# Idle products on TensorE in both layers of a graph network, and the edge counts taken from the one-hots on TensorE

## The chip, the core and the metric

The kernel is one launch on one core of a Trainium2 chip. The metric is the time of one execution on the device in microseconds (us). It was run three times; the median counts. All engines of a core run their own instruction streams and meet only through semaphores: TensorE (PE), VectorE (DVE), ScalarE (ACT), GpSimd (POOL) and SyncE (SP).

## What is computed

A graph of 6250 nodes (128 features) and 200,000 edges, sorted by their target node. Two layers run one after the other:

```python
# layer 0
ef  = relu(edge_attr @ We1 + be1) @ We2 + be2        # per edge, 64 -> 128 -> 128
ef  = ef * sigmoid(edge_weight @ Wt + bt)
msg = relu(concat([h[src], ef]) @ Wn1 + bn1) @ Wn2 + bn2
x   = x + (segment_sum(msg, dst) + h)                # h = relu(layernorm(x))
# layer 1
h   = relu(layernorm(x))
agg = segment_sum(h[src], dst)
x   = x + relu(relu((h + agg) @ W1 + b1) @ W2 + b2)
```

The kernel sums before it multiplies by Wn2, so that the bias bn2 has to be added once for each edge of a node. For that, layer 0 also needs the number of edges of each node.

## The kernel before

**Tiles.** Edges are cut into blocks of 512 (four tiles of 128, TB = 4), two blocks are a pair, four pairs (RING = 4, u = 0 to 3) a body. There are 196 pairs and 49 bodies. For one tile, GpSimd gathers 128 rows of a table in HBM with one indirect DMA (`gather_block`), so a pair has eight gathers and a body 32.

**Layer 0.** TensorE's part of one pair is `pair_step`, in this order: `hidden_products` of pair i (We1), `message_products` of pair i-2 (the half of Wn1 that meets the edge features), `aggregate` of pair i-3, `count_early`, and `edge_products` of pair i (We2). A product of 32-bit operands takes two passes over the array, so that 8 products of the code are 16 in the trace. `aggregate` multiplies the messages by one-hots (edge by node of a window of 64 nodes), eight products, and then, for the edge counts, a column of ones by `hot_sum`. `hot_sum` is made on VectorE by `sum_hots` (a reduction over the four tiles), and `hot_summed` tells TensorE of it. The last product of `aggregate` raises `agg_mm`. `count_early` builds, with TensorE, tables of how often a source occurs among the edges of a few target nodes. Its one-hots come from VectorE (`window_hots`), in two halves which are each made anew only when TensorE has used them (`c_hot`, `c_hot_free`); a dense window takes two or three visits.

VectorE's part of a pair is `window_hots`, `messages` (adds the gathered rows to the product), `add_sums` (adds the sums to `acc`, waits for `agg_mm`), `pair_hots0` (the one-hots), `sum_hots` and `weigh` (edge features by their weight, waits for `ef_mm` of `edge_products`).

GpSimd's part is `gather_body`. Ahead of the first four gathers of a pair it waits for `ef_mm` of the pair before, ahead of the second four for `agg_mm` of two pairs before. So the gathers are held back until TensorE has come so far.

**Layer 1.** The table now holds each row as three bf16 parts. TensorE's `sum_rows` multiplies a pair's gathered rows by `hot1` (24 products of 64 columns), and raises `slot1_free`, for which the gathers of the pair four later wait. VectorE makes `hot1` of a pair when it has added the sums of the pair before. Dense windows are not gathered: their count tables, stored in layer 0 or built now (`count_late`), are multiplied by the nodes in `row_sums`, 49 products of 32-bit operands, 98 in the trace. A step k of the loop over `NSTEP` has eight pairs, twelve `count_late` and three `row_sums` (`own_rows`, and `stored_rows` twice).

**What sets the order.** Each engine runs its stream in the order of the code; waits on semaphores tie them. Layer 0 is unrolled, layer 1 runs in loops.

**Buffers.** `hot` (one-hots of two pairs) also lends its memory to `hot1`, to one of the two `lefts`, and to two short rows at the start.

## Time and profile before

| | us |
|---|---|
| median of 3 runs | 3646.17 |
| fastest and slowest run | 3644.92, 3647.67 |
| span of the profiled execution | 3603.9 |

The profiled execution has only its span listed (from its first to its last instruction), no total of its own. The median of the runs is 42.3 us more than the span; what lies around the span is counted as these 42.3 us.

Busy shares of the span: PE 74%, weight loads 45%, DVE 54%, ACT 28%, POOL 58%. Layer 0's steady part runs from about 109 to 2440 us, layer 1's pairs from about 2676 to 3547 us. In a row of the timeline the columns are: start, length, engine, line, operation, tiles, shapes, count, and in brackets the idle time of the engine ahead of it and what ended that. `remote` stands where the profile has no instruction that ended just before the wait did, `issue` where it shows no semaphore at all. The starts of products are records of their issue; when their semaphores reach another engine is read from what that engine does.

### The profile page before, as it was taken

To read this page: it belongs to the slowest core of one execution; us is meant where nothing else is said; L and a number is where in the kernel's file an instruction comes from. 1 tells how busy PE (TensorE), PEld (TensorE's weight loads), DVE (VectorE), ACT (ScalarE), POOL (GpSimd) and SP (SyncE) were. 2 spreads that over 40 slices of the span, in tenths; PEclk is the share of its full clock that TensorE was granted. 3 is DMA by queue.
4 is the path that set the end of the run, shared out by engine and by line. 5 is a ranking of instruction groups with operands and counts; after the bars stand their busy time and mean duration, and the time that the engine had idled before them with its cause. 6 is when DMAs were issued, how large, how long until landed. Compare 5 with 4: busy or idle time off the path is not lost.

```text
span 3603.9 us, 51709 instructions
## 1 busy us (share of the span) xinstructions
PE 2652.8 (74%) x14584; PEld 1610.3 (45%) x14585; DVE 1962.6 (54%) x4063; ACT 1009.1 (28%) x1000; POOL 2098.5 (58%) x2125
## 2 busy tenths in 40 slices
PE   4687788877877778778877788785645766766766
PEld 3344444444444444444444444343332545544544
DVE  8665566655656566656655566665673333233333
ACT  3233333333333333333333333232231111111112
POOL 6566666666666666666666665555254555555552
PEclk8788888888888888878888888887875777877777
DMA  6444444444433343444344343333122434334332
GB/s 196 113 127 134 127 127 136 125 130 128 126 121 125 123 124 122 123 125 124 120 122 128 120 128 115 120 117 96 32 101 83 132 118 129 122 95 128 101 114 61
DMA packets 229418, 426.82 MB, mean 118 GB/s; under 512 B 82703, under 2 KB 141584, under 8 KB 229072
## 3 DMA queue, kind: packets, MB, share of 16 engines
q0 software_dynamic: 74752, 153.23, 16.3%
q1 hardware_dynamic: 103152, 177.42, 15.0%
q10 hardware_dynamic: 51266, 93.34, 7.4%
q8 instruction: 97, 1.59, 0.2%
q14 instruction: 151, 1.24, 0.1%
HBM read 364.35 MB, written 59.43 MB: 118 GB/s over the span
## 4 chain that ended last, share of the span: by engine, by line
PE 39%; issue 20%; DVE 17%; another core or an unknown queue 12%; DVEq 10%; SPq 1%; DMA 1%; ACT 0%; POOL 0%; ACTq 0%
PE ps L925 9%; PE ps L836 8%; PE ps L795 8%; DVE nodes L1185 5%; PE ps L804 5%; PE ps L815 4%; PE ps L787 3%; DVEq L1119 3%; DVEq L1165 2%; DVE hot L1140 2%; DVE acc L1127 1%; DVE arena L1185 1%; DVEq L1182 1%; PE ps L915 1%
## 5 line engine op out<-in xcount | busy, mean ns | idle before, releaser
L537 POOL DMA_INDIRECT big<-table,idx x2080 | 2032.9, 977 | 1375.8 <-issue 587.6
L836 PE MATMUL ps<-nodes 128*128 128x500 bf16 x1280 | 448.5, 469 | 335.8 <-DVE nodes L1185 180.3
L795 PE MATMUL ps<-arena,we 128*128 128x512 f32 x784 | 511.9, 784 | 29.7 <-issue 12.2
L640 ACT ACTIVATE big<-big 128x1024 f32<-128x1024 f32 x196 | 207.2, 1057 | 1074.3 <-DVE big L1134 917.5
L815 PE MATMUL ps<-hot,big 128*128 128x64 f32 x3136 | 395.9, 275 | 112.8 <-issue 86.0
L1185 DVE TENSOR_SCALAR nodes<-iota_k,win_off,nodes 128x500 bf16<-128x500 f16 x1280 | 453.7, 407 | 0.0
L815 PEld LDWEIGHTS ps<-hot,big 128*128 128x128 f32 x3136 | 381.6, 195 | 107.0 <-issue 104.6
L1182 DVE TENSOR_TENSOR nodes<-iota_b,nodes 128x384 bf16<-128x384 f16 (+1 forms) x492 | 245.4, 499 | 266.8 <-remote 174.8
L1134 DVE TENSOR_TENSOR big<-ps,big 128x1024 f32<-128x1024 f32 x196 | 239.3, 1221 | 244.2 <-issue 242.6
L836 PEld LDWEIGHTS ps<-nodes 128*128 128x128 bf16 x1280 | 106.3, 106 | 573.6 <-DVE nodes L1185 271.1
L630 ACT ACTIVATE arena<-ps,cols 128x1024 f32<-128x1024 f32 x196 | 218.5, 1115 | 418.7 <-PE ps L787 229.2
L719 ACT ACTIVATE arena<-ps 128x490 f32<-128x490 f32 x96 | 100.0, 1041 | 784.1 <-PE ps L839 601.4
L1127 DVE TENSOR_TENSOR acc<-ps,acc 128x128 f32 x392 | 113.9, 291 | 299.1 <-remote 250.3
L925 PE MATMUL ps<-acc,nodes 128*128 128x120 f32 x1568 | 225.1, 300 | 67.1 <-issue 60.6
L836 PE MATMUL ps<-arena 128*128 128x500 bf16 x384 | 167.5, 545 | 141.0 <-DVE arena L1185 114.4
L663 ACT ACTIVATE arena<-ps 128x490 f32<-128x490 f32 x192 | 199.1, 1037 | 236.8 <-remote 219.2
L1182 DVE TENSOR_TENSOR arena<-iota_b,arena 128x256 bf16<-128x256 f16 x192 | 80.9, 422 | 325.4 <-PE ps L836 178.9
L795 PEld LDWEIGHTS ps<-arena,we 128*128 128x128 f32 x784 | 172.9, 245 | 174.5 <-issue 169.4
L787 PE MATMUL ps<-arena,we 64*128 64x512 f32 x784 | 232.5, 669 | 22.7 <-DMA win_row<-win_d 18.2
L925 PEld LDWEIGHTS ps<-acc,nodes 128*128 128x128 f32 x1568 | 210.6, 215 | 77.6 <-issue 77.5
L635 ACT ACTIVATE arena<-arena,cols 128x1024 f32<-128x1024 f32 x196 | 240.9, 1229 | 0.0
L804 PEld LDWEIGHTS ps<-wn1b,ef 128*128 128x128 f32 x1568 | 187.2, 194 | 91.1 <-issue 91.1
(147 smaller groups left out, 2534.2 us busy)
## 6 DMA issues: line engine op xcount, KB each, us to landing
arena<-in_ew SPq DMA_DIRECT2D x196, 512.0 KB
arena<-in_ea SPq DMA_DIRECT2D x196, 256.0 KB
counts_d<-arena ACTq DMA_DIRECT2D x192, 245.0 KB
acc<-counts_d ACTq DMA_DIRECT2D x15, 2940.0 KB
big<-table,idx POOLq DMA_INDIRECT x2080
table<-big SPq DMA_DIRECT2D x7, 672.0 KB, 3.0
idx<-in_src SPq DMA_DIRECT2D x260, 4.0 KB
xs<-in_x SPq DMA_DIRECT2D x7, 448.0 KB, 5.5
```

The lines of the kernel that those rows point to most:

```text
L537: pool.indirect_dma_start(to(u, q, t), None, table, bass.IndirectOffsetOnAxis(ap=idx[:, u, at:at + 1], axis=0))\
L630: act.activation(hid[:, :, :].rearrange("p q c -> p (q c)"), p_hid2, ACT.Relu, bias=be1_c).then_inc(hid_made, 2)
L635: act.activation(v, v, ACT.Sigmoid, bias=bt_c, scale=wt_c).then_inc(tw_made, 2)
L787: pe.matmul(p_hid[q], we1[k, :], ea_s[k, u, :], start=True, stop=True).then_inc(hid_mm, 1)
L795: pe.matmul(p_ef[q], we2[:, :], hid[:, q, :], start=True, stop=True).then_inc(ef_mm, 1)
L804: i = pe.matmul(p_pre[q][:, t * D:(t + 1) * D], efs[m][:, q, t * P:(t + 1) * P], wn1b[:, :], start=True, stop=True)
L815: pe.matmul(p_agg[:, q, 0, :], msg[:, m, q, t, :], hot_f[:, m, q, t, :], start=(t == 0), stop=(t == TB - 1))
L836: m = pe.matmul(to, hots[:, t, :], keys[:, t, :], start=False, stop=True, skip_group_check=True)
L925: m = pe.matmul(to, nodes[:, a, :], sums[:, :, a, :], start=(a == 0), stop=(a == NT - 1))
L1134: dve.tensor_tensor(msg[:, u % 2, :, :, :].rearrange("p q t d -> p (q t d)"), p_pre2, rows[:, u, :, :, :].rearrange("p q t d -> p (q t d)" ...
L1182: dve.tensor_tensor(hots[:, h * half:h * half + n, :], iota_v.to_broadcast([P, n, P]), half_src.to_broadcast([P, n, P]), ALU.is_equal)
L1185: m = dve.tensor_scalar(keys[:, h * half + t, :], iota_k[:, :], win_off[:, bass.ds(win, 1)], key[:, h * n + t:NTILE + VP][:, bass.ds(at, 1 ...
```

## The change

1. `idle_products(to, count)` is new: products of two constant tiles (`iota_b`, 128x128 f16, as weights, and `iota_k`, 500 columns f16) into a bank whose content nobody reads. In layer 0, `FILL0` = 4 of them stand at the head of `hidden_products`, into the bank that the hidden products then overwrite, ahead of the wait for `ea_loaded`. In layer 1, `FILL1` = 3 of them stand at the head of `sum_rows`, ahead of its waits, and 3 behind it, into a bank of their own.
2. `sum_hots`, `hot_sum` and `hot_summed` are gone from VectorE. TensorE multiplies the ones by each of the four tiles of one-hots, four products that add up, where it had one. `agg_mm` comes with the last of the four.
3. `hot1` has memory of its own, and `lefts[1]` and the two short rows of the start lie elsewhere.

```diff
+FILL0 = 4
+FILL1 = 3
...
         lefts = [a[:, 0:GT * D].rearrange("p (t d) -> p t d", t=GT) for a in
-                 (ef[:, :, :].rearrange("p q c -> p (q c)"), hot_words.bitcast(F32))]
+                 (ef[:, :, :].rearrange("p q c -> p (q c)"), arena[:, sum(sizes):sum(sizes) + 2 * BLK])]
...
-        hot_sum = sb("hot_sum", [P, 2, 2, W], F32R)
-        cand_row, span_row = hot_words[0:1, 0:NB].bitcast(F32), hot_words[0:1, NB:2 * NB].bitcast(I32)
-        hot1 = hot[:, 0, 0, :, :].rearrange("p t w -> p (t w)").bitcast(BF16).rearrange("p (q t w) -> p q t w", q=2, t=TB)
+        cand_row, span_row = ef[0:1, 0, 0:NB], ef[0:1, 1, 0:NB].bitcast(I32)
+        hot1 = sb("hot1", [P, 2, TB, W], BF16)
...
+        p_idle = ps[:, 5 * BANK:5 * BANK + CK]
...
+            def idle_products(to, count):
+
+                for _ in range(count):
+                    pe.matmul(to, iota_b[:, :], iota_k[:, :], start=True, stop=True, skip_group_check=True)
+
             def hidden_products(b, u, n, first):
-                pe.wait_ge(ea_loaded[u], b * 16 + 16)
                 if not first:
                     pe.wait_ge(hid_made, n)
+                    idle_products(p_hid[0][:, 0:CK], FILL0)
+                pe.wait_ge(ea_loaded[u], b * 16 + 16)
...
-                pe.wait_ge(hot_summed, n + 2)
-                i = pe.matmul(p_agg[0:1, :, 1, :], ones[:, :], hot_sum[:, m, :, :], start=True, stop=True)
+                for t in range(TB):
+                    i = pe.matmul(p_agg[0:1, :, 1, :], ones[:, :], hot[:, m, :, t, :], start=(t == 0), stop=(t == TB - 1))
                 i.then_inc(agg_mm, 1)
...
             def sum_rows(b, u):
 
                 n = b * (2 * RING) + 2 * u
+                idle_products(p_idle, FILL1)
                 pe.wait_ge(hot1_made, n + 2)
...
                 i.then_inc(slot1_free, 1)
+                idle_products(p_idle, FILL1)
...
-            def sum_hots(n, m):
-
-                dve.wait_ge(hot_made, n + 2)
-                with nc.allow_low_precision("sums of four zeros and ones"):
-                    dve.tensor_reduce(hot_sum[:, m, :, :], hot[:, m, :, :, :].rearrange("p q t w -> p q w t"), AX.X, ALU.add)\
-                       .then_inc(hot_summed, 2)
-
...
                     pair_hots0(b if u >= 2 else b - 1, (u - 2) % RING)
-                    sum_hots(n - 4, u % 2)
                 weigh(n, u)
```

TensorE in layer 0, from the end of one pair's `count_early` to the counts of the next pair. Before:

```order
L839 MATMUL ps<-zeros 128x2
L795 MATMUL ps<-arena,we 128x512 x2
L787 MATMUL ps<-arena,we 128x512 x2
L804 MATMUL ps<-wn1b,ef 128x128 x8
L815 MATMUL ps<-hot,big 128x64 x8
L818 MATMUL ps<-hot_sum,ones 1x2x64
```

And now:

```order
L847 MATMUL ps<-zeros 128x2
L803 MATMUL ps<-arena,we 128x512 x2
L786 MATMUL ps<-iota_k,iota_b 128x500 x4
L795 MATMUL ps<-arena,we 128x512 x2
L812 MATMUL ps<-wn1b,ef 128x128 x8
L823 MATMUL ps<-hot,big 128x64 x8
L826 MATMUL ps<-hot,ones 1x2x64 x4
```

Four idle products (L786) stand between the edge products and the hidden products, and four count products (L826) where one (L818) was; nothing else moved.

VectorE in layer 0, between two pairs' `window_hots`. Before:

```order
L1134 TENSOR_TENSOR big<-ps,big 128x1024
...
L1127 TENSOR_TENSOR acc<-ps,acc 128x2x64
L1140 TENSOR_TENSOR hot<-ps,rel 128x512
L1147 TENSOR_REDUCE hot_sum<-hot 128x128
L1154 SCALAR_TENSOR_TENSOR ef<-ps,cols,arena 128x1024
```

And now:

```order
L1144 TENSOR_TENSOR big<-ps,big 128x1024
...
L1137 TENSOR_TENSOR acc<-ps,acc 128x2x64
L1150 TENSOR_TENSOR hot<-ps,rel 128x512
L1157 SCALAR_TENSOR_TENSOR ef<-ps,cols,arena 128x1024
```

The reduction between the one-hots and `weigh` is gone.

TensorE in layer 1, a pair followed by the 49 products of `row_sums` and the next pair. Before:

```order
L839 MATMUL ps<-zeros 128x2
L910 REGISTER_ALU
L915 MATMUL ps<-hot,big 128x64 x24
L929 ISA
L930 REGISTER_ALU
L925 MATMUL ps<-acc,nodes 128x120 x49
L910 REGISTER_ALU
```

And now:

```order
L847 MATMUL ps<-zeros 128x2
L786 MATMUL ps<-iota_k,iota_b 128x500 x3
L919 REGISTER_ALU
L924 MATMUL ps<-hot,big 128x64 x24
L786 MATMUL ps<-iota_k,iota_b 128x500 x3
L939 ISA
L940 REGISTER_ALU
L935 MATMUL ps<-acc,nodes 128x120 x49
L786 MATMUL ps<-iota_k,iota_b 128x500 x3
```

Each pair of layer 1 has three idle products ahead of its 24 products and three behind, so six lie between one `slot1_free` and the next.

## Rows read from the trace of the kernel before

**Rows 1.** The page's first line.

```profile
span 3603.9 us, 51709 instructions
```

**Rows 2.** Busy time by stretch: PE, weight loads, DVE, ACT, POOL, clock, DMA share, GB/s.

```profile
109.00:2440.00 2331.00, 1850.86 (x9112) 1050.07 (x9112) 1411.30 (x2716) 790.62 (x738) 1438.70 (x1471) 0.84 0.41 125
2676.00:3547.00 871.00, 585.38 (x4298) 414.49 (x4296) 282.92 (x847) 99.98 (x96) 491.08 (x512) 0.72 0.37 110
```

**Rows 3.** POOL's waits, 109 to 2440 us: total, times, longest.

```profile
POOL big L537 <- remote: 330.9, 145, 3.7
POOL big L537 <- PE ps L795: 124.7, 39, 8.8
POOL big L537 <- PE ps L818: 32.9, 8, 13.0
```

**Rows 4.** Groups by line, whole span: busy us, mean ns, idle before and releasers.

```profile
L1147 DVE TENSOR_REDUCE hot_sum<-hot 128x128 fp32r<-128x512 f32 x196 | 204.7, 1044 | 21.0 <-DVE hot L1140 0.9
L818 PE MATMUL ps<-hot_sum,ones 128*1 128x128 f32 x196 | 49.3, 252 | 27.0 <-issue 26.7
```

**Rows 5.** Timeline of POOL, a run of 16 gathers and the wait behind it.

```profile
326.18 0.94 POOL L537 DMA_INDIRECT big<-table,idx  x1 [2.45 <-remote]
...
349.94 0.94 POOL L537 DMA_INDIRECT big<-table,idx  x1 [3.65 <-remote]
```

**Rows 6.** Timeline of PE over the same stretch.

```profile
331.82 1.98 PE L795 MATMUL ps<-arena,we 128*128 128x512 f32 x4
...
336.68 1.67 PE L815 MATMUL ps<-hot,big 128*128 128x64 f32 x14
...
343.94 0.27 PE L818 MATMUL ps<-hot_sum,ones 128*1 128x128 f32 x1 [2.53 <-issue]
...
348.14 2.13 PE L836 MATMUL ps<-nodes 128*128 128x500 bf16 x4 [1.94 <-issue]
...
350.32 3.50 PE L795 MATMUL ps<-arena,we 128*128 128x512 f32 x4
```

**Rows 7.** Busy time in two stretches of it, columns as in rows 2.

```profile
326.00:339.00 13.00, 10.59 (x68) 7.18 (x66) 11.04 (x21) 4.86 (x5) 9.88 (x10) 1.00 0.48 147
339.00:349.00 10.00, 1.71 (x6) 0.89 (x7) 0.48 (x2) 2.24 (x2) 5.66 (x6) 0.54 0.40 125
```

**Rows 8.** Timeline of DVE over the same stretch.

```profile
349.06 1.23 DVE L1134 TENSOR_TENSOR big<-ps,big 128x1024 f32<-128x1024 f32 x1 [9.57 <-issue]
```

**Rows 9.** Timeline of POOL, a later body.

```profile
1868.45 0.94 POOL L537 DMA_INDIRECT big<-table,idx  x1 [3.43 <-remote]
...
1876.98 0.94 POOL L537 DMA_INDIRECT big<-table,idx  x1 [3.67 <-PE ps L795]
...
1883.56 0.94 POOL L537 DMA_INDIRECT big<-table,idx  x1 [1.83 <-remote]
```

**Rows 10.** Timeline of PE in that body.

```profile
1859.83 1.44 PE L836 MATMUL ps<-nodes 128*128 128x500 bf16 x6
1869.58 2.86 PE L836 MATMUL ps<-nodes 128*128 128x500 bf16 x6 [8.31 <-DVE nodes L1185]
...
1872.48 3.59 PE L795 MATMUL ps<-arena,we 128*128 128x512 f32 x4
...
1880.66 0.25 PE L818 MATMUL ps<-hot_sum,ones 128*1 128x128 f32 x1
```

**Rows 11.** Timeline of POOL in layer 1.

```profile
3024.49 0.94 POOL L537 DMA_INDIRECT big<-table,idx  x1 [3.38 <-PE ps L915]
...
3050.90 0.94 POOL L537 DMA_INDIRECT big<-table,idx  x1 [2.29 <-remote]
```

**Rows 12.** Timeline of PE in layer 1, a pair with its `row_sums`.

```profile
3006.98 12.23 PE L925 MATMUL ps<-arena,nodes 128*128 128x120 f32 x98
...
3022.80 0.88 PE L915 MATMUL ps<-hot,big 128*128 128x64 bf16 x13 [0.53 <-issue]
```

More of the change, by code:

```diff
@@ L208, in gnn_program @@
         hot = sb("hot", [P, 2, 2, TB, W], F32R)
-        hot_words = hot[:, :, :, :, :].rearrange("p m q t w -> p (m q t w)")
         efs = [ef, arena[:, sum(sizes):sum(sizes) + 2 * BLK].rearrange("p (q c) -> p q c", q=2)]
@@ L293, in gnn_program @@
         hot_made = sem("hot_made")
-        hot_summed = sem("hot_summed")
         rel_made = sem("rel_made")
@@ L1274, in sweep @@
                 pair_hots0(NBODY - 1, RING - 2)
-                sum_hots(s * NB + (NB - 4), 0)
                 messages(s * NB + (NB - 2), s, NBODY - 1, RING - 1)
@@ L1278, in sweep @@
                 pair_hots0(NBODY - 1, RING - 1)
-                sum_hots(s * NB + (NB - 2), 1)
                 add_sums(s * NB + (NB - 2), NB - 2, s * NPAIR + NPAIR)
```

## The prediction

> **What bounds the kernel now.** I read the busy time by stretch first, then who waits for whom on each engine, then the timeline of single bodies. TensorE is busy for 79% of layer 0 and 67% of layer 1, at a granted clock of 0.84 and 0.72 of full speed [rows 2]. That looks like a TensorE bound with a cold clock, which idle products would be right for. The queue that never rests is another: GpSimd's. A gather is issued every 1.25 us (0.94 and 0.30 between), so the 1,471 gathers of the 2,331 us of layer 0 take 1,839 us, and what is left are its waits, 330.9 + 124.7 + 32.9 = 488.5 us over 192 waits, about 10.4 us in each of 47 bodies [rows 2, 3]. In layer 1, 512 gathers take 640 of 871 us. GpSimd is "58% busy" only because the 0.30 us between gathers is not counted. So time is gained or lost only where one of these waits gets shorter or longer.
>
> What ends the waits: most are put to "remote", since TensorE's product had been issued long before. In the body shown, a run of 16 gathers begins at 326.18 and ends at 346.3, and the next gather starts at 349.94 [rows 5]. TensorE ran 68 products in 13 us at clock 1.00 and then 6 in the next 10 us, at 0.54, though nothing that it waited for was missing by the profile (idle put to "issue") [rows 6, 7]. VectorE sat idle 9.57 us for its products [rows 8]. In the later body the products were all issued by 1861.3, yet GpSimd, VectorE and TensorE went on at 1868.5, 1868 and 1869.6, behind the end of the gather run at 1865.0 [rows 9, 10]. I take from it that while gathers run on for long, TensorE's completions reach the others late and in the end TensorE itself stops, and that all is released 1 to 2.5 us behind the end of the run. I do not know why. It means that a wait of 2 to 3.5 us follows a run whatever TensorE did during it, and only work that it still has left then lengthens the wait.
>
> **The change, part by part.**
>
> *Idle products, layer 0.* Four for each of 195 pairs. The nearest row is the counting product of 500 bf16 columns: six in 1.44 us, 0.24 each, at full clock, and six in 2.86, 0.48 each, at half [rows 10]. So 0.96 us of TensorE a pair, 1.9 at half clock.
>
> *Count products.* Three more a pair. One takes 0.25 us alone [rows 4]; the 14 products of rows 6 come every 0.12 us (1.67 / 14). I take 0.12, since they follow one another: 0.36 us a pair, and 0.75 at the most. Both edits together are 1.3 us a pair, about 255 us of TensorE in layer 0. TensorE is idle for 480 us of it [rows 2], so it fits, mostly beside gathers. Where it does not: behind a long run. TensorE got through some 68 products before it stopped [rows 7]; with seven more a pair among them, about seven useful ones more are left when the run ends, at 0.12 us: 0.84. The count product that releases the gathers had already been issued at 343.94 in the old order [rows 6] and now would not be. Part is hidden by the release, which comes late anyway. I take 0.7 us for each of 47 bodies: **+33 us**. Ends: 0, since the body of rows 9 waits 3.43 us with nothing left to do; and 2.0 us (four idle products at 0.48 and the rest in part), +94.
>
> *The reduction on VectorE.* 1.04 us for each of 196 pairs, 204.7 us in all [rows 4]. The count product never waited for it (the 27 us before it are all "issue"). VectorE stands idle for 39% of layer 0 [rows 2], and the chains that end GpSimd's waits do not hold it: behind a release they run over the window's one-hots, the messages, the counting products and the edge products [rows 9, 10]. I take **0**; ends 0 and -47 (1 us a body, if it shortens one of them).
>
> *The moved wait for `ea_loaded`, `hot1` and `lefts` in other memory.* No wait on them shows among GpSimd's [rows 3]: 0.
>
> *Idle products, layer 1.* Six for each of 64 pairs, 1.44 us a pair at full clock, 2.9 at half. In five of eight pairs of a step, TensorE only has a pair and some counting, and the wait is the shortest there is, 2.29 us [rows 11]; hidden. In the three with `row_sums`, 98 + 24 products fill the time: the pair's last products end at 3023.7, behind the run's end at 3021.1, and GpSimd goes on at 3024.49 [rows 11, 12]. There all six lie on its path: 24 x 1.44 = **+35 us**. Ends: 0, and 24 x 2.9 = +69.
>
> *Clock.* The edge products behind a release take 3.50 and 3.59 us, and 1.98 at full clock [rows 6, 10]. 39 of GpSimd's waits end with these products [rows 3, 9]. Idle products can't help them: they stand behind them in the stream, and TensorE is stopped, or waits in `count_early`, when the clock falls. I take 0. The Trainium skill, "TensorE: Matmul & The Clock Gate", section "HAM oscillation — how this bites in real kernels", says that a wait between bursts brings the clock down and each burst begins cold; the trace agrees (0.54 in the stretch in which TensorE stood). By that page work in the pauses is the remedy; here none of the added work falls into the pause. The same page gives TensorE a queue of 64 instructions (section "Architectural detail: the array is 16× 32×32, not 1× 128×128"). By it, idle products would take places in the queue that useful ones now have, close to the count of rows 7; a queue of that kind would make the term behind a run larger, not smaller.
>
> **Sum.** 33 + 0 + 0 + 35 = +68 us. Span 3603.9 [rows 1] + 68 = 3671.9, and with the 42.3 us around it 3714.
>
> **The rivals.**
>
> *The clock rises after all* (faster). More activity in each pair may keep the clock up through the short waits, and so at the edge products that GpSimd waits for: 1.6 us at each of 39 waits is -62 us, and in layer 1, at 0.72, the row sums may lose some 20. Against it stand the costs above, at their lower ends. -82 at best, about -40 with part of the costs: 3606. For it speaks the clock of 0.72 to 0.84; against it that the waits with a cold clock are the long ones, of 8 to 10 us [rows 8, 10], which no added product fills.
>
> *All of it is hidden* (no change). The wait behind a run is the same with or without work left (3.65 and 3.43 us) [rows 5, 9], and layer 1's three pairs hide the six products in issue gaps of 0.53 us [rows 12]. 3646, within 7 us.
>
> *TensorE becomes the bound* (far slower). If it can't catch up between gather runs, all the work counts: 1.3 us x 188 pairs + 1.44 x 64 = +336: 3982. It decides when TensorE's stalled time (about 8 us in a body of 48) can't be made up; against it stand 480 us of idle time.
>
> **How the numbers follow.** Forecast (some of it exposed): 0.50, 3714, its own range 3654 to 3775. Clock: 0.27, 3606. Hidden: 0.15, 3646. TensorE the bound: 0.08, 3982. A measurement of this kernel can tell about 0.2%, 7 us, from no change. Faster is 0.27, same 0.15, slower 0.58. For 8 in 10, the range leaves out the far slower case and the deep end of the clock case (below -56 us), and the last part of the forecast's: 3590 to 3775. The upper end is the two upper bounds added, +163, less the part that would need both at once.
>
> **What would show it.** In the changed profile: the gathers still every 1.25 us, GpSimd's waits in layer 0 at about 520 us instead of 488, and in layer 1 longer only in pairs with row sums. VectorE's busy time down by 205 us and its idle time up. Clock in layer 0 within 0.02 of 0.84, and edge products behind a long wait still at 3.5 us. If instead the clock is 0.9 or more and the waits that end with edge products are down from 3.67 to about 2, the clock rival was right. If GpSimd's waits are now ended by TensorE everywhere, with TensorE's busy share above 90%, it is the bound. The forecast is wrong at its root if the runs of gathers have another length than now: then the number of waits in a body, three or four, changes, and each is worth 2 to 3.5 us.

## The result

The change makes the kernel slower: 3684.86 us (median of four runs, 3673.09 to 3696.65) against 3646.92 us for the kernel before beside it, a ratio of 1.0091 [1.0062, 1.0121]. That is +33 us (23 to 44) on 3647; the two medians alone lie 38 us apart, and the argument goes by the ratio and its interval. A second group of runs, in which the kernel before had a median of 3659.5 us, gave 1.0085 [1.0056, 1.0115]. The forecast was 3714 us, +1.9%. The direction and the bound were right, the size was twice the measured one.

The changed kernel's profiled execution has this span and busy time on its page (the first line answers to [rows 1]):

```profile
span 3671.3 us, 54635 instructions
...
PE 2843.8 (77%) x16336; PEld 1745.1 (48%) x16337; DVE 1767.0 (48%) x3867; ACT 1009.6 (28%) x1000; POOL 2080.8 (57%) x2125
```

Set against [rows 1] the spans differ by 67.4 us, almost exactly the +68 of the sum. That match is false, as the experiments show: some 41 of the 67 us belong to the level of the chip and not to the kernel (a run's time is its span and 1.8 us, so the profile of before came from a run of 3605.7 us, where the median shown with it is 3646).

Busy time by stretch of the changed kernel, columns as in [rows 2], and a stretch of 11 us and one of 2 us out of the body below:

```profile
109.00:2440.00 2331.00, 1935.81 (x10248) 1138.18 (x10244) 1214.26 (x2498) 780.29 (x728) 1395.99 (x1450) 0.90 0.40 123
2676.00:3547.00 871.00, 606.79 (x4364) 416.21 (x4364) 282.83 (x793) 106.65 (x134) 466.57 (x479) 0.78 0.35 108
1397.80:1409.00 11.20, 10.94 (x59) 6.25 (x58) 6.86 (x12) 4.29 (x5) 6.61 (x7) 1.00 0.32 95
1409.00:1411.10 2.10, 0.00 (x0) 0.10 (x1) 0.00 (x0) 1.01 (x1) 0.94 (x1) 1.00 0.98 314
```

The clock rose from 0.84 to 0.90 and from 0.72 to 0.78, VectorE lost its reduction, TensorE is busier, and GpSimd issued 21 gathers fewer in the same 2,331 us. POOL's waits in layer 0, as in [rows 3]:

```profile
POOL big L539 <- remote: 331.9, 140, 3.4
POOL big L539 <- PE ps L803: 133.2, 44, 12.5
POOL big L539 <- PE ps L826: 86.0, 38, 10.7
```

Together 551.1 us in 222 waits, where [rows 3] have 488.5 in 192. So GpSimd waits more often, not longer at a time (2.5 us in the mean in both). A body of the changed kernel, POOL's timeline, only the gathers behind a wait (the idle time in brackets):

```profile
1373.84 0.94 POOL L539 DMA_INDIRECT big<-table,idx  x1 [2.44 <-remote]
...
1381.28 0.94 POOL L539 DMA_INDIRECT big<-table,idx  x1 [2.59 <-PE ps L803]
...
1388.03 0.95 POOL L539 DMA_INDIRECT big<-table,idx  x1 [1.84 <-PE ps L826]
...
1400.40 0.94 POOL L539 DMA_INDIRECT big<-table,idx  x1 [2.60 <-remote]
...
1412.80 0.94 POOL L539 DMA_INDIRECT big<-table,idx  x1 [2.72 <-remote]
```

The 32 gathers of a body are numbered from 0; these waits stand in front of gathers 4, 8, 12, 20 and 28. TensorE in the same body:

```profile
1374.97 2.86 PE L844 MATMUL ps<-nodes 128*128 128x500 bf16 x6 [6.18 <-DVE nodes L1188]
...
1377.88 2.50 PE L803 MATMUL ps<-arena,we 128*128 128x512 f32 x4
1380.21 1.01 PE L786 MATMUL ps<-iota_k,iota_b 128*128 128x500 f16 x4
1381.15 1.13 PE L795 MATMUL ps<-arena,we 64*128 64x512 f32 x4
...
1385.81 0.43 PE L826 MATMUL ps<-hot,ones 128*1 128x128 f32 x4
...
1408.34 0.58 PE L786 MATMUL ps<-iota_k,iota_b 128*128 128x500 f16 x2
1411.12 0.37 PE L786 MATMUL ps<-iota_k,iota_b 128*128 128x500 f16 x1 [2.19 <-issue]
1411.83 0.37 PE L786 MATMUL ps<-iota_k,iota_b 128*128 128x500 f16 x1 [0.34 <-issue]
1412.13 1.18 PE L795 MATMUL ps<-arena,we 64*128 64x512 f32 x4
```

Three things are to be seen. The edge products (L803) behind a wait take 2.50 us, where those of [rows 10] take 3.59; over the whole stretch one takes 678 ns in the mean, 785 before, at the higher granted clock. The four count products take 0.43 us against 0.25 for one [rows 10]. And TensorE does 59 products in 11 us and stops in the middle of the idle products, for 2.19 us "issue": two idle products were done ahead of the stop, and the pair's own hidden products L795 come behind it. Layer 1, a step's pairs with row sums, POOL and then PE:

```profile
3079.49 0.94 POOL L539 DMA_INDIRECT big<-table,idx  x1 [4.38 <-PE ps L924]
...
3093.88 0.95 POOL L539 DMA_INDIRECT big<-table,idx  x1 [3.16 <-PE ps L924]
```

```profile
3077.18 0.79 PE L786 MATMUL ps<-iota_k,iota_b 128*128 128x500 f16 x3
3077.82 0.86 PE L924 MATMUL ps<-hot,big 128*128 128x64 bf16 x24
3078.51 0.80 PE L786 MATMUL ps<-iota_k,iota_b 128*128 128x500 f16 x3
```

The three idle products in front of the gathered rows' products (L924) lie on GpSimd's path (the gather at 3079.49 follows the products L924 that end at 3078.68); the three behind end at 3079.31, while its release is on the way.

### The profile page after: what moved, and what is told of

It reads as the page before. It is cut to its first block, busy times and chain, and to the rows that moved or that the text cites. A ratio compares the mean times of both kernels' runs of the same rounds, so it can differ in the third digit from the quotient of the medians.

```text
span 3671.3 us, 54635 instructions
## 1 busy us (share of the span) xinstructions
PE 2843.8 (77%) x16336; PEld 1745.1 (48%) x16337; DVE 1767.0 (48%) x3867; ACT 1009.6 (28%) x1000; POOL 2080.8 (57%) x2125
## 4 chain that ended last, share of the span: by engine, by line
PE 47%; issue 20%; DVE 13%; another core or an unknown queue 11%; DVEq 8%; DMA 1%; ACT 0%; POOL 0%; ACTq 0%; SPq 0%
PE ps L935 8%; PE ps L844 8%; PE ps L803 8%; PE ps L812 6%; PE ps L823 5%; PE ps L786 4%; DVE nodes L1188 4%; PE ps L795 3%; DVEq L1129 2%; DVEq L1168 1%; DVE arena L1188 1%; DVE nodes L1185 1%; DVEq L1185 1%; DVEq L1188 1%
## 5 line engine op out<-in xcount | busy, mean ns | idle before, releaser
L844 PE MATMUL ps<-nodes 128*128 128x500 bf16 x1280 | 394.6, 435 | 281.3 <-DVE nodes L1188 178.8
L803 PE MATMUL ps<-arena,we 128*128 128x512 f32 x784 | 446.3, 683 | 41.9 <-issue 28.9
L786 PE MATMUL ps<-iota_k,iota_b 128*128 128x500 f16 x1164 | 343.1, 409 | 60.6 <-issue 39.1
L1185 DVE TENSOR_TENSOR nodes<-iota_b,nodes 128x384 bf16<-128x384 f16 (+1 forms) x492 | 245.8, 500 | 266.5 <-remote 228.3
L795 PE MATMUL ps<-arena,we 64*128 64x512 f32 x784 | 242.7, 651 | 18.7 <-issue 16.4
L844 PE MATMUL ps<-arena 128*128 128x500 bf16 x384 | 148.7, 488 | 138.4 <-DVE arena L1188 103.5
L812 PEld LDWEIGHTS ps<-wn1b,ef 128*128 128x128 f32 x1568 | 204.7, 207 | 104.4 <-issue 77.4
L1185 DVE TENSOR_TENSOR arena<-iota_b,arena 128x256 bf16<-128x256 f16 x192 | 81.1, 422 | 353.5 <-PE ps L844 187.0
L812 PE MATMUL ps<-wn1b,ef 128*128 128x128 f32 x1568 | 229.9, 300 | 22.5 <-issue 22.0
```

Source lines behind the costliest of these rows:

```text
L786: pe.matmul(to, iota_b[:, :], iota_k[:, :], start=True, stop=True, skip_group_check=True)
L795: pe.matmul(p_hid[q], we1[k, :], ea_s[k, u, :], start=True, stop=True).then_inc(hid_mm, 1)
L803: pe.matmul(p_ef[q], we2[:, :], hid[:, q, :], start=True, stop=True).then_inc(ef_mm, 1)
L812: i = pe.matmul(p_pre[q][:, t * D:(t + 1) * D], efs[m][:, q, t * P:(t + 1) * P], wn1b[:, :], start=True, stop=True)
L844: m = pe.matmul(to, hots[:, t, :], keys[:, t, :], start=False, stop=True, skip_group_check=True)
L1185: dve.tensor_tensor(hots[:, h * half:h * half + n, :], iota_v.to_broadcast([P, n, P]), half_src.to_broadcast([P, n, P]), ALU.is_equal)
```

## Experiments

Every ratio is against the kernel before on the same chip in the same group of runs; the median of that kernel in the group is given as its level, since it turned out to matter. L0 is the time from the first gather of body 2 to that of the last body (bodies counted from 1), L1 that from layer 1's first gather to the first gather of its last pair, both from the trace of one execution. That one execution can lie 20 us from the median of its kernel (`fill1_only`: 3605.8 and 3625.8 us), and L0 runs from 2391.6 to 2403.5 us over the four executions that have neither idle nor new count products in layer 0.

| kernel | level us | ratio | L0 us | L1 us |
|---|---|---|---|---|
| before (the page shown ahead) | - | - | 2398.5 | 858.3 |
| before_again | 3604.7 | 0.9991 [0.9967, 1.0015] | 2399.5 | 865.3 |
| before_third | 3602.8 | 1.0009 [0.9988, 1.0029] | 2403.5 | 871.1 |
| counts_only | 3604.7 | 0.9935 [0.9908, 0.9962] | 2393.0 | 866.5 |
| counts_again | 3600.8 | 0.9962 [0.9939, 0.9985] | 2393.8 | 855.3 |
| fill0_only | 3604.7 | 1.0009 [0.9985, 1.0032] | 2411.4 | 850.9 |
| fill0_again | 3600.8 | 1.0018 [0.9999, 1.0036] | 2406.7 | 855.2 |
| fill1_only | 3604.7 | 1.0051 [1.0027, 1.0075] | 2391.6 | 879.1 |
| counts_fill0_two | 3602.8 | 0.9956 [0.9935, 0.9977] | 2391.6 | 858.1 |
| counts_fill0_again | 3600.8 | 1.0012 [0.9986, 1.0039] | 2409.9 | 855.1 |
| fill0_seven | 3602.8 | 1.0128 [1.0101, 1.0155] | 2449.7 | 861.9 |
| seven_again | 3600.8 | 1.0089 [1.0063, 1.0115] | 2436.9 | 869.1 |
| free_gathers | 3604.4 | 1.0857 [1.0784, 1.0931] | 2704.5 | 864.2 |
| counts_fill0 | 3659.5 | 1.0037 [1.0015, 1.0059] | 2435.5 | 892.3 |
| counts_fill1 | 3659.5 | 0.9964 [0.9932, 0.9996] | 2391.2 | 913.1 |
| after | 3646.9 | 1.0091 [1.0062, 1.0121] | 2436.1 | 902.5 |
| after_again | 3659.5 | 1.0085 [1.0056, 1.0115] | 2437.4 | 917.0 |
| fill0_short | 3649.8 | 1.0028 [1.0003, 1.0053] | 2452.3 | 899.4 |
| fill0_long | 3649.8 | 1.0024 [1.0002, 1.0046] | 2430.7 | 888.1 |

### What holds GpSimd: gathers without their waits, and rows without gathers

```diff
-                gather_body(b, b >= NBODY - 2)
+                gather_body(b, True)
```

> Before, with GpSimd's waits for ef_mm and agg_mm taken out of layer 0 (they only hold the gathers back; the wait for the rows' buffer and the indices stay). Theory A (while gathers run on, TensorE's completions come late and TensorE stops in the end; each pause of GpSimd releases them): runs of gathers get longer than 16, TensorE stands longer behind its first 60 to 70 products, and layer 0 is slower or no faster, although 10 us of waits a body are gone. Rival E (the late completions have nothing to do with the gathers; GpSimd's queue is simply the bound): layer 0 falls by nearly its 10 us a body, some 400 us, towards 41.3 us a body.

Its waits of POOL in layer 0:

```profile
POOL big L537 <- DVE big L1134: 658.5, 111, 12.5
POOL big L537 <- issue: 409.9, 1203, 13.6
```

8.6% slower although gathers wait for less. The bodies take 58 us where they took 51, longer runs of gathers are followed by longer waits (5.8 us in the mean, 2.8 before), and those for the messages of VectorE (which itself waits for TensorE) sum to 658.5 us. So the waits in the kernel before are not only cost: without them the stops get longer.

In `plain_rows2` layer 0's rows come as plain transfers issued by SyncE:

```diff
+                    for t in range(TB):
+                        sp.dma_start(rows[:, u, q, t, :], table0[(q * TB + t) * P:(q * TB + t + 1) * P, :])\
+                          .then_inc(gathered[u][q], 16)
```

> Before, but in layer 0 the rows of a pair come by plain transfers of 128 rows each from SyncE's queue, of the same size and behind the same waits, in place of GpSimd's indirect gathers (wrong rows, so the output is not the reference's). Theory A (gathers that run on delay TensorE's completions and stop it): no stretch of 10 us in which TensorE stands with 'issue' behind it, clock near 1.0, a body below 40 us. Rival F (TensorE's own stream or the traffic of the transfers does it): the same stops in every body as before, about 51 us a body.

Ratio 0.9338 [0.9287, 0.9389]. Busy time of layer 0, and TensorE's edge products (L805) and hidden products (L797, which read `ea`) with the idle time before them:

```profile
109.00:2440.00 2331.00, 1829.48 (x9724) 1146.12 (x9724) 1566.03 (x3014) 851.92 (x793) 18.90 (x10) 0.92 0.44 131
```

```profile
L805 PE MATMUL ps<-arena,we 128*128 128x512 f32 x768 | 399.3, 644 | 0.0
...
L797 PE MATMUL ps<-arena,we 64*128 64x512 f32 x768 | 247.0, 723 | 415.1 <-DMA arena<-in_ea 396.3 <-DMA win_row<-win_d 18.8
```

No idle time of TensorE's is left that the profile puts to "issue" at these lines, nor at any other of layer 0, where the kernel before has 293 us of it; what TensorE waits for are the transfers of `ea`. VectorE still waits for its messages, 283.3 us in all and up to 7.5 us at a time, but now because the products come late and not their completion. VectorE and then TensorE:

```profile
1021.34 1.22 DVE L1144 TENSOR_TENSOR big<-ps,big 128x1024 f32<-128x1024 f32 x1 [7.04 <-issue]
```

```profile
1018.45 2.80 PE L814 MATMUL ps<-wn1b,ef 128*128 128x128 f32 x16
```

The products end at 1021.25 and the messages start 0.09 us later. Taken over all messages that VectorE had to wait for, this delay is 0.09 us in the middle and 0.5 us at most here (115 of them); in the kernel before it is 6.6 us in the middle, and over 1 us in 50 of 51. So late completions and stops come with the indirect gathers of GpSimd. Of the forecast of theory A a clock near 1.0 (it is 0.92) and a body below 40 us (some 48) did not show: `ea` is late in their place, whose loads SyncE now issues between the row transfers and their waits. Through what the gathers act on TensorE stays open: their addresses, their descriptors and GpSimd's own work all went with them.

### The parts of the change

> The kernel before, unchanged. Theory D (the profiled execution that the forecast was built on was a fast one of its kind: 3603.9 us of span against a median of 3646): the spans listed for its runs lie some 2 us under their times, and a profile of it has a span near 3640, with the missing 35 to 40 us in GpSimd's waits of layer 0 or in layer 1's pairs with row sums. Rival: the spans are some 42 us under the times, as the forecast took it.

> The change without its idle products (both constants 0): four count products on TensorE, no reduction on VectorE. Theory A (only GpSimd's waits count; the cost lies in the idle products): within 10 us of before, clock 0.80 to 0.81 as before. Rival B (the count products, which now end each pair's sums and release the gathers, are the cost of layer 0): 20 to 35 us above before.

> Before, with four idle products a pair in layer 0 alone; the reduction stays on VectorE. Theory A: 20 to 35 us above before, all of it in layer 0, since four of the seven added products are these; clock of layer 0 near 0.90. Rival B: within 10 us of before. Rival C (the lower time on VectorE pays a part back in the full change): here more than in the full change's layer 0, over 40 us.

> Before, with six idle products a pair in layer 1 alone. Theory A: 30 to 45 us above before, in the three pairs of each step that have row sums; the others stay at 12.3 to 12.5 us. If the two layers don't add up with the other parts, the executions of before are spread by more than one part's cost.

The edits are the numbers of the change itself: `FILL0 = FILL1 = 0` in the changed kernel is `counts_only`, which so also has the other places of `hot1` and `lefts` and the moved wait for `ea_loaded`; the other two are the kernel before with `idle_products` in one layer and the moved wait. (The idle products stand ahead of the hidden products and behind the edge products of the pair before; some of the recorded expectations say "in front of the edge products".) Counts alone make the kernel 0.65% faster (18 us by the medians, 23 by the ratio), layer 0's idle products change nothing that can be measured, layer 1's cost 0.5%. They add up to nothing, and the change costs 0.9%. That looked like an interaction, and the next group asked which pair of parts has it.

> The full change again, beside the same runs of before as its parts. If the parts simply add (-18 for the count products, +3 for the idle products of layer 0, +21 for those of layer 1), it is 6 us above before. If the count products and the idle products of layer 0 together cost more than apart (theory G: the seven added products a pair pass the number that TensorE gets through before it stops behind a run of gathers, four or three don't), it is 30 to 45 us above.

> The change without the idle products of layer 1. Theory G: 15 to 30 us above before, with layer 0 near 2436 us from its second to its last body, as in the full change, against 2399 before and 2411 with idle products alone. Parts that add: 15 us below before, layer 0 near 2405.

> The change without the idle products of layer 0. Parts that add: within 8 us of before, layer 0 at 2393 us as with the count products alone, layer 1 from its first to its last gather near 880. If layer 1 is instead near 902, as in the full change, what costs there are the idle products together with the own memory of hot1, or with where the loops begin.

Layer 1's idle products again are worth 1.0085 / 1.0037, +0.48% (18 us of 3659), as alone (18 us of 3605). Their place is as forecast in kind: averaged over the steps of layer 1, of the eight pairs the first takes 14.6 us instead of 13.3 and the second 16.9 instead of 15.7 (`fill1_only` against the mean of three executions of the kernel before), and the others stay within 0.1 us of the range of these three. For the sixth pair, the third with row sums, that says little: it takes from 15.4 to 17.9 us in these three. Counts with layer 0's idle products cost +0.37%, where the parts give -0.55%.

`counts_fill1` is the third kernel of this group, and it tells most about the change as it was measured. It is the changed kernel without the idle products of layer 0, and 13 us faster than before, where parts that add were to be within 8 us; its layer 0 is at 2391.2 us, near the 2393 expected. So on this chip layer 0's four idle products cost 43 us (medians 3687.4 and 3644.3; 44 us by the ratios, 1.0085 / 0.9964), nearly all of it in L0: 2391.2 us without them, 2435.5 and 2437.4 with them. Their gathers in the same stretch, without them and (`counts_fill0`) with them:

```profile
L539 POOL DMA_INDIRECT big<-table,idx x1472 | 1422.9, 967 | 910.7 <-issue 404.1 <-remote 365.9 <-PE ps L803 113.9
```

```profile
L539 POOL DMA_INDIRECT big<-table,idx x1446 | 1391.6, 962 | 940.7 <-issue 388.4 <-remote 343.7 <-PE ps L803 122.6
```

The gathers are alike and the waits are not. Added up over 47 bodies, GpSimd's idle time is 931 us without them and 979 us in each of the three executions with them. Most of the 48 us stands in front of gather 4 (58 us in 17 waits over 1.2 us without, 92 to 101 us in 31 to 37 with) and of gather 28 (104 us, then 115 to 119).

### Is it the number of products, and is it the kernel at all?

The edits are `FILL0 = 2`, `FILL1 = 0` in the changed kernel, and `FILL0 = 7` in `fill0_only`.

> The changed kernel with two idle products in front of layer 0's edge products where it has four, and none in layer 1. Measured so far, each beside the kernel before: counts alone -0.65%, four idle products alone +0.1%, both +0.37% where the sum would be -0.55%. Theory G (what TensorE still has left behind a run of gathers depends on how many products a pair has; past some number the last pair's completion misses a run and a body has one wait more): between the two, anywhere from -0.65% to +0.37%, with layer 0's gathers of bodies 2 to 47 spread over 2393 to 2435 us; at the end of layer 0 a body has either four long waits (little lost) or five (all lost). Rival (the parts add, and the interaction seen was a difference between chips): -0.6%, 2400 us.

> The kernel before with seven idle products in front of layer 0's edge products, the counts as before. Tells whether the lost time belongs to the number of products that stand in a pair, whichever they are, or to counts and idle products together. Theory G, by number: seven more a pair is what counts and four idle products together add, and these are longer (0.24 us each), so at least +0.37%, layer 0 at 2435 us or more. Rival H (idle products cost their own small price, and the interaction comes from the reduction that VectorE no longer makes, which shifts its order of work): +0.1% x 7 / 4 = +0.2% at the most, layer 0 near 2415 us.

> The kernel before once more, for a profile on this chip. The same kernel has had medians of 3604.7, 3604.4, 3646.9 and 3659.5 us in different groups of runs. If the level of this group is near 3650, its profile shows by stretch where the 45 us between the levels lie: in layer 0 (2398 us between the gathers of body 2 and of the last body on the fast level) or in layer 1 (858 to 865 us from first to last gather). Ratio 1.00 +- 0.2%.

Seven idle products cost 1.3% while the reduction is still there, so VectorE's missing reduction isn't needed for a loss. With two a pair the kernel stays 0.44% faster than before. The profile of before_third came from the lower level, and so it doesn't show where the levels differ. Whether it is their number or their time:

```diff
-                    pe.matmul(to, iota_b[:, :], iota_k[:, :], start=True, stop=True, skip_group_check=True)
+                    pe.matmul(to[:, 0:64], iota_b[:, :], iota_k[:, 0:64], start=True, stop=True, skip_group_check=True)
```

> Seven idle products in front of layer 0's edge products, as in the kernel that was 1.28% slower than before, but of 64 columns where they had 500: as many products, almost none of the time (7 x 0.24 = 1.7 us a pair then, 7 x 0.06 = 0.4 us or less now). Tells number from time. Theory N (each product that stands in a pair takes a place in what TensorE can get through during a run of gathers, however short it is): still about +1.3%. Theory T (it is the time that the products take, while TensorE has to catch up behind a run): within 0.3% of before.

```diff
-FILL0 = 7
+FILL0 = 2
...
-                    idle_products(p_hid[0][:, 0:CK], FILL0)
+                    for _ in range(FILL0):
+                        pe.matmul(p_hid[0], we2[:, :], hid[:, 0, :], start=True, stop=True, skip_group_check=True)
```

> Two idle products of 512 fp32 columns instead of seven of 500 bf16: 4 product records at 0.49 us each in the trace, 1.98 us a pair, so more time than the seven had (1.68 us) with fewer records (4 where they were 7; four bf16 ones, 0.96 us, cost +0.1%). Theory N (number): +0.1% as with four. Theory T (time): +1.3% or more.

Neither short nor long ones make the jump: +0.28% and +0.24%. But these ran on a chip of the higher level, so four kernels, with and without counts and idle products, were run on one chip:

> The count products alone, a second time, with the three kernels below on one chip. Measured on another chip: -0.65%. If parts and levels of chips are apart, again -0.65% +- 0.3%.

> Four idle products in layer 0 alone, a second time. +0.1% on the first chip. Theory X (the jump to +1.3% with seven, and to +0.37% with counts, belongs to the kernel): +0.1% here as well. Theory C (the jump belongs to the chip it was measured on): on a chip on which the two kernels below are at about +0.3% or more, this one is too.

> Count products and four idle products in layer 0, a second time (+0.37% before, on a chip on which neither part was measured alone). Theory X: +0.37% here too, where the two parts above add to -0.55%. Theory C: the sum of what counts_again and fill0_again show, within 0.3%.

> Seven idle products in layer 0, a second time. +1.28% on a chip on which neither the short nor the long ones (+0.28% and +0.24%) were measured. Theory X: +1.3% again, so that neither number nor time alone makes the jump, but both together. Theory C: near +0.3% to +0.5%, on a line with four (0.1%), short and long ones.

On this chip, of the lower level, the parts are -0.38% and +0.18%, both together +0.12%; the excess over their sum is 0.3% with an uncertainty of 0.4% (the three intervals added in squares). **Here the interaction of 0.9% is not confirmed.** Theory C isn't shown for that: with the counts in place, four idle products cost 13 us here (3590.5 and 3603.6 us) and 43 us on the chip of `counts_fill1`. By the means of all runs it is 17 and 45 us, 28 apart with an uncertainty of 15, and in L0 it is 16 and 45 us. What they cost alone at the higher level was not run. The jump with seven is confirmed (+0.9% after +1.3%).

What differs between the levels shows in two executions of the same kernel, `counts_fill0` (level 3659.5) and `counts_fill0_again` (3600.8): the gathers of layers 0 and 1, with busy time, mean ns of one and the idle time before them (layer 0 of `counts_fill0` is the second row above; here its layer 1, then both layers of the other).

```profile
L539 POOL DMA_INDIRECT big<-table,idx x467 | 450.5, 965 | 386.9 <-PE ps L924 180.2 <-issue 138.2 <-remote 68.4
```

```profile
L539 POOL DMA_INDIRECT big<-table,idx x1464 | 1412.4, 965 | 921.7 <-issue 396.5 <-remote 294.1 <-PE ps L803 141.9
...
L539 POOL DMA_INDIRECT big<-table,idx x508 | 489.5, 964 | 375.7 <-PE ps L924 149.5 <-issue 149.0 <-remote 77.2
```

A gather takes the same on both (962 and 965 ns, 965 and 964); the waits don't: in layer 0's stretch 50 us more of "remote" and 19 less behind L803, in layer 1's 31 more behind L924, with 18 and 41 gathers fewer in the same times. The spans are 3669.7 and 3603.9, and of these 66 us 26 lie in L0 and 37 in L1. So executions of one kernel can lie 66 us apart in their waits alone, and a difference of spans between two chips isn't one between kernels. The kernel before was never profiled at the higher level. `counts_fill1`, which was, has an L0 as at the lower level (2391.2 us, with 2393.0 and 2393.8 for the counts alone), so that layer 0, as far as this one execution shows, is slower there only with idle products.

### Where the waits stand

Added up over 19 late bodies (25 to 43, counted from 1) from the gather records: how many have a wait over 1.2 us in front of gather 28, and the mean of the waits over 1.2 us in front of gather 8 (there in all 19 bodies, with the counts alone in 16 and 17).

| kernel | level | wait at 28, bodies of 19 | wait at 8, us |
|---|---|---|---|
| before, before_again, before_third | lower | 7, 5, 6 | 3.8, 3.6, 3.8 |
| fill1_only | lower | 5 | 3.7 |
| counts_only, counts_again | lower | 6, 4 | 3.6, 3.8 |
| fill0_only, fill0_again | lower | 15, 15 | 3.3, 3.2 |
| counts_fill0_two | lower | 16 | 3.7 |
| counts_fill0_again | lower | 19 | 3.8 |
| fill0_seven, seven_again | lower | 18, 17 | 5.1, 5.0 |
| counts_fill1 | higher | 18 | 3.6 |
| counts_fill0 | higher | 19 | 3.0 |
| after, after_again | higher | 19, 19 | 3.6, 3.3 |
| fill0_short | higher | 13 | 4.3 |
| fill0_long | higher | 19 | 2.8 |

At the lower level, idle products in layer 0 go with one more wait in a late body, at gather 28: in 15 to 19 bodies with them, in 4 to 7 without. That they are its cause in general isn't so: at the higher level `counts_fill1` has it in 18 bodies with no idle product in layer 0, and there it is the wait at gather 4 that they lengthen. The long wait at gather 8 is much longer with seven of them. With four it is a little shorter in these late bodies, but not over all 47 (129 to 132 us together in the kernel before, 140 and 130 us with four, 179 and 161 us with seven). A late one in `seven_again`, ended by the edge products, reads

```profile
2216.31 0.94 POOL L540 DMA_INDIRECT big<-table,idx  x1 [11.22 <-PE ps L804]
```

With seven short ones it is 4.3 us and with two long ones 2.8 us, which speaks for their number there and not their time. Those two have one execution each on a chip of the other level: a hint, not shown.

### Why the counts are faster: the gathers themselves

The same row, layer 0, of `before_again` and then of `counts_again`:

```profile
L537 POOL DMA_INDIRECT big<-table,idx x1473 | 1441.8, 979 | 892.2 <-issue 406.4 <-remote 341.2 <-PE ps L795 123.6
```

```profile
L539 POOL DMA_INDIRECT big<-table,idx x1477 | 1431.0, 969 | 903.0 <-issue 395.5 <-remote 281.9 <-PE ps L803 126.2
```

GpSimd waits no less without the reduction (892.2 and 903.0 us of idle time), but a gather takes less. From start to start in unbroken runs it is 1287 to 1290 ns in three executions of the kernel before, 1282 to 1289 in seven others that keep the reduction, and 1270 to 1277 in all eight executions without it: some 13 ns for each of 1,472 gathers, -19 us, against +11 us of longer waits. These two leave some -8 us for layer 0, of 14 to 23 us (by the medians 10 to 18); where the rest lies one execution each can't show. Most gathers take 0.94 us in both kernels; the mean comes from some 230 longer ones. There are as many of these in both kernels, but all they take above 0.94 us is 54 us in `before_again` and 36 in `counts_again`. One of them in `before_again`, and VectorE beside it and the gather ahead of it:

```profile
1320.99 0.95 POOL L537 DMA_INDIRECT big<-table,idx  x1 [0.30 <-issue]
1322.24 1.37 POOL L537 DMA_INDIRECT big<-table,idx  x1 [0.30 <-issue]
1323.91 0.95 POOL L537 DMA_INDIRECT big<-table,idx  x1 [0.30 <-issue]
```

```profile
1321.40 0.42 DVE L1182 TENSOR_TENSOR nodes<-iota_b,nodes 128x256 bf16<-128x256 f16 x1
1321.73 0.73 DVE L1185 TENSOR_SCALAR nodes<-iota_k,win_off,nodes 128x500 bf16<-128x500 f16 x2
1322.37 0.42 DVE L1182 TENSOR_TENSOR nodes<-iota_b,nodes 128x256 bf16<-128x256 f16 x1
1322.70 0.73 DVE L1185 TENSOR_SCALAR nodes<-iota_k,win_off,nodes 128x500 bf16<-128x500 f16 x2
```

The two one-hot operations start in both gathers, and only the second gather is longer. What counts is which operation starts, and when. In `before_again` 219 of the 229 long gathers have an L1185 (the one-hots made with a scalar, 16-bit in and out) that starts 0.07 to 0.5 us behind their own start, and of the 333 gathers with such a start these 219 are long. Of the 301 in which only another operation of VectorE starts in that time, L1182 in 149 of them, 5 are long. Gathers in which the reduction L1147 starts take 0.943 us, as those in which nothing starts (0.944). So the reduction holds no gather; L1185 seems to, and without the reduction it does so for less time: the gathers in which it starts take 1.05 us in the mean in `before_again` and 1.02 in `counts_again`, those in which the messages start 1.21 and 1.01. Why, no run shows.

The Trainium skill, "SBUF — State Buffer", section "SBUF: two separate sides", says that VectorE and GpSimd share a pair of ports under an exclusive lock, which a VectorE operation takes in a 2-port mode or with two inputs in SBUF, and that a GpSimd-issued DMA can't write its descriptors while VectorE runs an operation in such a mode. The rows agree in kind: the gathers that have the 16-bit operation with a scalar beside them are the long ones. No run moved the one-hots, so the cause is read from coincidence.

## Why the prediction was wrong

**The bound** was right. GpSimd's gathers with their waits set the pace; TensorE went from 79% to 83% busy and the time follows GpSimd.

Two terms of the sum failed by their size: the reduction, put at 0, and layer 1, put at +35. They are told first.

**The reduction, 0 with an end at -47.** The step that failed is that "the chains that end GpSimd's waits do not hold it", from which the term was taken as 0. Count products in place of the reduction give -23 and -14 us at the lower level, where the kernel was run with them alone. At the higher level, that of the result, they weren't run alone; what is left of the +31 us of `after_again` when the 44 us of layer 0's idle products and the 17 us of layer 1's are taken off is about -30 us, if the parts add there. The reasoning looked only at waits, and these did not get shorter; the gathers did. "1.25 us per gather" was taken as fixed and is a mean that VectorE sets in part. That accounts for some of the gain and not for all of it.

**Layer 1, +35.** The mechanism was right and the size wrong: +18 us twice. Two of eight pairs are seen exposed, with 1.2 to 1.3 us each where 1.44 was taken for three; the third varies too much from run to run to tell. In the last stretch shown, only the products in front of the sums count.

**Layer 0, +33 for idle and count products.** The sum took 0.7 us for each of 47 bodies, for "about seven useful ones more" left when the run ends. This is the term that the level decides. In the group of `after_again`, at the higher level, the four idle products cost 43 us beside the new counts, 0.9 us a body, so the term was not too large there. At the lower level they cost 3 and 6 us alone and 13 us beside the counts. Idle and count products together with the missing reduction, put at +33, measured +14 us (`counts_fill0`) and +4 us (`counts_fill0_again`). The mechanism is in part seen: added products do push useful ones behind the stop (the rows at 1408.34 to 1412.13), but the wait that follows there is 2.72 us, within the 2 to 3.5 us that were said to come whatever TensorE did; the added time stands in more waits, not in longer ones. The Trainium skill, "TensorE: Matmul & The Clock Gate", section "Architectural detail: the array is 16× 32×32, not 1× 128×128", gives TensorE a queue of 64 instructions, by which the prediction expected this term to be larger. The stops after 59 and 68 products lie near it, but no run here tells such a queue from another cause. The "wrong at its root" clause came true in part: waits over 1.2 us are 3.8 to 3.9 in a body before, 4.2 with four idle products at the same level, and 4.5 in the changed kernel where `counts_fill1` at its level has 4.0.

**The clock, 0.** The forecast was within 0.02 of 0.84, and it is 0.90; even `fill0_only` has 0.88. The statement that idle products can't help the edge products behind a wait fell: an edge product takes 735 ns in the mean in `fill0_only` and 678 in the changed kernel, where it took 785. Half of the clock rival came true with that. The other half, that GpSimd waits less, didn't: its waits that end with these products are 3.0 us in the mean (44 of them) and were 3.2 (39), not about 2, and in front of gather 8 it waits no less over all bodies. The Trainium skill, "TensorE: Matmul & The Clock Gate", section "HAM oscillation — how this bites in real kernels", points at idle gaps as what brings the clock down; here the granted clock did rise with work outside the longest gaps, and no gain in GpSimd's waits came of it.

**The 42.3 us "around the span".** A misreading. A run's time is its span + 1.8 us (3673.09 and 3671.3). The profile of before came from an execution at the level of 3604, the median shown from one of 3647. Since it was only added back, the 3714 stood on the right base; but a difference of 67 us between spans of two chips would have passed as proof.

**The sum** then reads, at the level of the result (the ratios of one group of runs): about -30 (counts without the reduction, by difference) + 44 (layer 0's idle products) + 17 (layer 1's) = +31 us, where +68 was forecast from 0, 33 and 35. The -30 isn't measured, it closes the sum. One check is not by difference: +0.37% for `counts_fill0` and the +0.51% of `fill1_only` make 0.88%, and 0.85% was measured. At the lower level the same parts are about -18, +13 and +18; the whole change was not run there, and from `counts_fill0_again` and `fill1_only` I estimate +0.6%. That the forecast of 3714 us came no further off owes something to chance, since its layer 0 left out a cost of about 10 us and a gain of about 30. Why layer 0's idle products cost three times as much at the higher level stays open.

`counts_only` is the version to keep: 0.65% and 0.38% faster than the kernel before in two groups, and so faster than the changed kernel. Both groups are of the lower level; at the higher one the nearest kernel is `counts_fill1`, 0.36% faster than before with layer 1's idle products still in it.

## What to carry to other kernels

A part that is off the bound can still lengthen the bound's own instructions: compare the mean of one, not only the waits. Idle products raised the clock here and gained nothing, since GpSimd's gathers set the pace: in layer 0 four a pair cost 0.1 to 0.2% alone, 0.5 and 1.2% beside the new counts at the lower and the higher level, and seven cost 0.9 to 1.3%. Before spans of two kernels are set against each other, run the unchanged kernel on the same chip, and take a change apart on the chip on which it was measured.

## What was not expected of the hardware

- While GpSimd issues indirect gathers back to back, TensorE's completions reach VectorE late (6.6 us in the middle, up to 12) and TensorE stops, in the two stretches counted after 59 and 68 products. Gathers without waits: +8.6%. Plain transfers of as many rows: -6.6%, and the delay is 0.09 us in the middle and 0.5 at most.
- An indirect gather of 128 rows, 0.94 us on GpSimd, takes longer (1.37 us in the row shown) in 219 of the 333 cases in which VectorE's 16-bit operation L1185 starts 0.07 to 0.5 us into it, and in 5 of 301 in which another operation does.
- The same kernel has medians of 3601 to 3605 us in four groups of runs on three chips and of 3647 to 3660 in three more groups. In the one kernel profiled at both, the gathers are alike and only the waits differ.
